# A fused audio block on one core: inputs loaded by pairs, activation tables requested ahead, filler matmuls, and new instruction orders

### What does this kernel compute?

```python
def tower(x):                                  # x: (8, 375, 128)
    # token block
    h = silu(conv1(x, w_compress) + b)         # 128 -> 64
    h = silu(conv3(h, w_main) + b)             # 64 -> 64, width 3
    h = conv1(h, w_expand) + b                 # 64 -> 128
    y = layer_norm(h + x) * g + b
    ff = gelu(y @ w_ff1.T + b) @ w_ff2.T + b   # 128 -> 64 -> 128
    y = layer_norm(ff + y) * g + b
    h = max_over_3_tokens(y)                   # 373 tokens
    # attention
    n = layernorm(h)
    h = h + softmax((n @ Wq + bq) * scale @ (n @ Wk + bk).T) @ n
    # experts
    n = layernorm(h)
    w, idx = top2(softmax(relu(n @ gw1 + gb1) @ gw2 + gb2))
    w = softmax(w)
    return h + sum_e combine(w, idx)[:, e] * (gelu(n @ we1[e] + be1[e]) @ we2[e] + be2[e])
```

### What was edited?

- The inputs x and xt are loaded with one DMA for each pair of batches in place of one for each batch, and x of a pair follows its xt. The bias row `row_be` is loaded from ScalarE's queue. `wq` and `wk` are still loaded after all of xt and two pairs of x.
- Ahead of the first piece that needs another table (Silu, Gelu, Exp), ScalarE runs an activation of one element with that function, at the point where it arrives there, before it waits for the piece's input.
- TensorE gets six filler pieces `w.0` to `w.5` of 5, 2, 1, 4, 2 and 1 matmuls of `ident` with `ident`, whose results nothing reads, and its wait for `wc` moves from before the list to a1.
- The second feed-forward product a6, which was issued for both batches of a pair at once, is issued for each batch by itself, with the same matmuls.
- All order strings and PSUM bank numbers are new. In TensorE's, the pieces before b1.0 are the same but for the fillers; behind the last L2 stand 32 D1 and 17 D2 pieces (before: 33 and 17).

```diff
@@ PE_ORDER @@
-a1.0:0 a1.1:1 a2.0:0 a2.1:2 a2.2:1 a2.3:3 a3.0:2 a3.1:0 a1.2:1 a3.2:3 a3.3:4 a1.3:5 a2.4:2 a2.5:1 bf.0:5 a2.6:0
-a2.7:6 a4.0:5 a3.4:1 a4.1:0 a3.5:2 a5.0:0 a6.0:0 a6.1:4 a4.2:1 a4.3:3 a3.6:6 a3.7:5 a5.1:3 a4.4:1 a7.0:0 a6.2:1
-a7.1:2 a6.3:0 a4.5:6 hr.0:2 hr.1:6 a5.2:4 a4.6:3 a7.2:1 a6.4:6 a7.3:0 a6.5:3 b1.0:0 b1.1:1 bq.0:0 bk.0:5 bq.1:1
-bk.1:4 sc0.0:5 sc1.0:1 a4.7:4 sc2.0:6 sc0.1:0 sc1.1:3 sc2.1:5 a7.4:1 pt0.0:6 pt1.0:2 pt2.0:0 a5.3:1 at.0:0
-pt0.1:5 pt1.1:3 hr.2:6 a6.6:1 pt2.1:2 a7.5:4 a6.7:7 at.1:5 h1.0:6 hr.3:3 D1.0:6 D1.1:4 b1.2:0 D1.2:5 D1.3:4
-D1.4:3 bq.2:0 bk.2:4 D1.5:3 h1.1:5 a7.6:0 sc0.2:1 g1.0:5 sc1.2:0 b1.3:3 g2.0:5 sc2.2:7 bq.3:3 bk.3:5 a7.7:0
...
+w.0:1 a1.0:0 w.1:1 a2.0:0 a2.1:1 a1.1:2 a3.0:1 a3.1:0 a2.2:2 a2.3:3 a1.2:4 a3.2:3 a3.3:1 a2.4:4 a2.5:2 a1.3:0
+bf.0:4 a4.0:2 a3.4:5 a2.6:0 a2.7:6 a4.1:4 a3.5:3 a5.0:4 w.2:7 a4.2:1 a3.6:6 a6.0:4 a6.1:5 a4.3:1 a3.7:0 a5.1:1
+a4.4:2 w.3:7 a7.0:4 a6.2:3 a7.1:5 a6.3:2 w.4:7 a4.5:5 hr.0:4 hr.1:6 a4.6:1 w.5:7 a5.2:4 a7.2:3 a6.4:4 a7.3:3
+a6.5:1 b1.0:0 b1.1:3 bq.0:0 bk.0:3 bq.1:2 bk.1:0 sc0.0:3 sc1.0:2 sc2.0:0 sc0.1:6 sc1.1:5 sc2.1:3 pt0.0:0 pt1.0:2
+pt2.0:4 a4.7:6 a7.4:0 a7.5:1 at.0:4 a5.3:1 hr.2:3 pt0.1:0 pt1.1:5 pt2.1:6 a6.6:1 at.1:3 hr.3:0 h1.0:6 a6.7:4
+D1.0:6 b1.2:3 D1.1:5 D1.2:6 bq.2:3 bk.2:0 h1.1:5 a7.6:1 D1.3:3 sc0.2:5 g1.0:6 b1.3:0 D1.4:4 sc1.2:1 bq.3:0
...
@@ DVE_ORDER @@
-a3.0 a3.1 bf.0 l1.1 a3.2 a3.3 l1.2 a3.4 a6.0 a6.1 a3.5 a4.4 l2.1 a3.6 mp.0 a6.2 a6.3 hr.0 hr.1 a4.6 a3.7 l3.0
-mp.1 a6.4 a6.5 bq.0 be1.0 bk.1 sc0.0 l2.5 sc1.0 sc2.0 sc0.1 sc1.1 sc2.1 a4.7 pt0.0 at.0 pt1.1 pt0.1 hr.2 a6.6
-a6.7 at.1 mp.2 hr.3 l4.1 bq.2 bk.2 h1.1 a7.6 sc0.2 l2.7 sc1.2 b1.3 g2.0 sc2.2 g3.0 sc0.3 sc1.3 sc2.3 a7.7 cw.0
...
+a3.0 a3.1 l1.0 a3.2 bf.0 a4.0 a3.3 l1.2 a3.4 l1.3 a4.2 a6.0 a6.1 l1.4 a3.5 a4.4 a3.6 a6.2 mp.0 a6.3 a4.5 hr.0
+hr.1 a7.2 a3.7 l3.1 mp.1 a6.4 a6.5 l1.7 sc0.0 sc1.0 sc2.0 sc0.1 l2.4 l2.5 sc1.1 sc2.1 a7.4 be1.0 at.0 pt0.1 hr.2
+a6.6 at.1 a6.7 hr.3 l4.1 mp.2 l3.3 sc0.2 a7.6 b1.3 sc1.2 sc2.2 bk.3 a7.7 g2.0 sc0.3 sc1.3 sc2.3 pt0.2 pt1.2 g3.0
...
@@ ACT_ORDER @@
-a1.0 a1.1 a2.0 a2.1 a2.2 a2.3 a1.2 a1.3 a2.4 l1.0 a2.5 a2.6 a4.0 a2.7 a4.1 a5.0 l1.3 a4.2 a4.3 l1.4 a5.1 l2.0
-a7.0 a7.1 l1.5 a4.5 l1.6 hr.0 a5.2 hr.1 l2.2 l2.3 a7.2 a7.3 l3.1 b1.0 b1.1 l1.7 bk.0 bq.1 l2.4 sc0.0 sc1.0 sc2.0
-sc0.1 a7.4 pt1.0 pt2.0 sc1.1 sc2.1 a5.3 pt2.1 a7.5 hr.2 l4.0 h1.0 l3.2 dg.0 dg.1 hr.3 dg.2 b1.2 dg.3 dg.4 l2.6
...
+a1.0 a2.0 a2.1 a1.1 a2.2 a2.3 a1.2 a2.4 a2.5 a1.3 l1.1 a2.6 a2.7 a4.1 a5.0 a4.3 a5.1 l2.0 l2.1 a7.0 a7.1 l1.5
+l1.6 hr.0 l2.2 hr.1 a5.2 l2.3 a4.6 l3.0 a7.3 b1.0 b1.1 bq.0 bk.0 bq.1 bk.1 sc0.0 sc1.0 sc2.0 sc0.1 pt0.0 pt1.0
+pt2.0 a4.7 sc1.1 sc2.1 a7.5 a5.3 pt1.1 pt2.1 hr.2 l4.0 h1.0 l3.2 hr.3 dg.0 b1.2 l2.6 dg.1 bq.2 bk.2 h1.1 dg.2
...
@@ POOL_ORDER @@
-xb.0 xb.1 xb.2 p1.0 p1.1 xb.3 xb.4 xb.5 p1.2 p1.3 xb.6 p1.4 p2.0 p2.1 p1.5 xb.7 p1.6 p2.2 p2.3 p3.0 p3.1 p1.7
...
+xb.0 xb.1 xb.2 xb.3 p1.0 p1.1 p1.2 xb.4 xb.5 p1.3 xb.6 xb.7 p1.4 p2.0 p2.1 p1.5 p1.6 p2.2 p2.3 p3.0 p3.1 p1.7
...
@@ below the orders @@
+WARM = (5, 2, 1, 4, 2, 1)
...
+        tiny = sb("tiny", [1, len(ACT_ORDER.split())])
...
-            def load_xt(b):
-                sp.dma_start(xt_sb[:, b, :], xt[:, b, :]).then_inc(s_xt[b // 2], 16)
-
-            def load_x(b):
-                sp.dma_start(x_sb[:, b, :], x[b].rearrange("(p j) d -> p (j d)", j=NJ)).then_inc(s_x[b // 2], 16)
+            def load_xt(q):
+                sp.dma_start(xt_sb[:, 2 * q:2 * q + 2, :], xt[:, 2 * q:2 * q + 2, :]).then_inc(s_xt[q], 16)
+
+            def load_x(q):
+                sp.dma_start(x_sb[:, 2 * q:2 * q + 2, :],
+                             x[2 * q:2 * q + 2].rearrange("b (p j) d -> p b (j d)", j=NJ)).then_inc(s_x[q], 16)
 
             sp.dma_start(wc_p[:], wc).then_inc(S["wc"], 16)
-            for b in range(4):
-                load_xt(b)
-            for b in range(2):
-                load_x(b)
-            sp.dma_start(row_be[:], b_rows[:, 0:D].broadcast_to([P, D])).then_inc(S["rows"], 16)
-            for b in range(4, B):
-                load_xt(b)
+            for q in range(2):
+                load_xt(q)
+                load_x(q)
+            load_xt(2)
             sp.dma_start(wf1_p[:], wf1).then_inc(S["wmid"], 16)
             for s in range(2):
                 sp.dma_start(wf2_d[HALF[s], :], wf2).then_inc(S["wmid"], 16)
-            for b in range(2, 4):
-                load_x(b)
-            for dst, src in ((bias128, b128), (wq_sb, wq), (wk_sb, wk)):
+            sp.dma_start(bias128[:], b128).then_inc(S["wmid"], 16)
+            load_xt(3)
+            for dst, src in ((wq_sb, wq), (wk_sb, wk)):
                 sp.dma_start(dst[:], src).then_inc(S["wmid"], 16)
-            for b in range(4, B):
-                load_x(b)
+            for q in range(2, Q):
+                load_x(q)
             sp.dma_start(gw1_p[:], gw1).then_inc(S["wt"], 16)
             for s in range(2):
                 sp.dma_start(gw2_p[HALF[s], s, :], gw2).then_inc(S["wt"], 16)
@@ -470,7 +472,7 @@
                         pool.tensor_tensor(nmr[i][:, n % 2, :], mv[i][:, n % 2, :, 0], nrs[i][:], ALU.mult)\
                             .then_inc(s_nmr[i], 1)
                 if name == "xb":
-                    pool.wait_ge(s_x[n // 2], 32)
+                    pool.wait_ge(s_x[n // 2], 16)
...
             for s in range(2):
                 act.dma_start(bias64[HALF[s], 0:4], b64).then_inc(S["b64"], 16)
+            act.dma_start(row_be[:], b_rows[:, 0:D].broadcast_to([P, D])).then_inc(S["rows"], 16)
             for s in range(2):
                 act.dma_start(wm_d[HALF[s], :, :], wm).then_inc(S["wm"], 16)
             for s in range(2):
@@ -527,7 +530,16 @@
                                           scale=rstd[i][:, n % 2, j:j + 1])
                 return last
 
+            tables = {ACT.Silu: ("a1", "a2"), ACT.Gelu: ("a5", "dg", "gl"), ACT.Exp: ("sc0", "sc1", "sc2", "g2")}
+            table, loaded = None, 0
+            act.wait_ge(S["b64"], 32)
             for name, n in pieces(ACT_ORDER):
+
+                for kind, names in tables.items():
+                    if name in names and kind != table:
+                        table = kind
+                        act.activation(tiny[:, loaded:loaded + 1], bias64[0:1, 0:1], kind)
+                        loaded += 1
                 if (name, n) == ("a5", 0):
 
                     act.wait_ge(S["wmid"], 16 * 6)
@@ -947,11 +959,16 @@
 
             pe.wait_ge(S["ident"], 4)
             pe.wait_ge(S["pad"], 3)
-            pe.wait_ge(S["wc"], 16)
             for name, n in pieces(PE_ORDER):
                 b, s = n // 2, n % 2
+                if name == "w":
+
+                    f = claim(name, n)
+                    for _ in range(WARM[n]):
+                        pe.matmul(f[:, 0:D], ident[:], ident[:], start=True, stop=True)
                 if name == "a1":
-                    pe.wait_ge(s_xt[n], 32)
+                    pe.wait_ge(S["wc"], 16)
+                    pe.wait_ge(s_xt[n], 16)
                     f = claim(name, n, ("hc1", n + 1))
                     for s in range(2):
                         last = pe.matmul(f[HALF[s], 0:T], wc_p[:], xt_sb[:, 2 * n + s, :], start=True, stop=True)
@@ -1002,17 +1019,15 @@
                     for s in range(2):
                         last = pe.matmul(f[HALF[s], 0:T], wf1_p[:], y_t[:, 2 * n + s, :], start=True, stop=True)
                     last.then_inc(S["a5"], 1)
-                if name == "a6" and s == 1:
+                if name == "a6":
                     wait(pe, "f1", b + 1)
-                    fs = [claim(name, n - 1, nth("n2", n - 1)), claim(name, n, nth("n2", n))]
+                    f = claim(name, n, nth("n2", n))
                     for j in range(NJ):
-                        for i in range(2):
-                            pe.matmul(fs[i][0:P, j * D:(j + 1) * D], f1[HALF[i], b % 2, j * P:(j + 1) * P],
-                                      wf2_d[HALF[i], :], start=True, stop=False)
-                        for i in range(2):
-                            last = pe.matmul(fs[i][0:P, j * D:(j + 1) * D], y_t[:, n - 1 + i, j * P:(j + 1) * P], ident[:],
-                                             start=False, stop=True)
-                    last.then_inc(S["a6"], 2)
+                        pe.matmul(f[0:P, j * D:(j + 1) * D], f1[HALF[s], b % 2, j * P:(j + 1) * P], wf2_d[HALF[s], :],
+                                  start=True, stop=False)
+                        last = pe.matmul(f[0:P, j * D:(j + 1) * D], y_t[:, n, j * P:(j + 1) * P], ident[:],
+                                         start=False, stop=True)
+                    last.then_inc(S["a6"], 1)
                 if name == "a7":
                     wait_nth(pe, "n2", n)
                     f = claim(name, n, nth("y2", n))
```

(47 more changed lines are left out.)

17 lines of the change are left out of this document (13 added, 4 removed).

### Where does the old version spend its time?

How to read it: one execution, slowest core, us unless ns; L and a number is a source line. 1 busy time by engine, 2 the same in 40 slices (tenths; PEclk the granted TensorE clock), 3 DMA queues, 4 the chain that set the end, 5 groups by cost and what they waited for, 6 DMA issues and landing times.

```text
span 264.1 us, 5282 instructions
## 1 busy us (share of the span) xinstructions
PE 238.9 (90%) x1604; PEld 184.9 (70%) x1604; DVE 155.0 (59%) x644; ACT 149.8 (57%) x307; POOL 120.8 (46%) x204
## 2 busy tenths in 40 slices
...
GB/s 141 187 141 231 273 414 419 420 422 418 278 2 0 0 1 2 1 2 21 30 43 58 23 48 42 129 122 151 235 290 236 120 41 72 44 73 87 61 50 58
...
## 3 DMA queue, kind: packets, MB, share of 16 engines
...
HBM read 10.28 MB, written 21.28 MB: 120 GB/s over the span
## 4 chain that ended last, share of the span: by engine, by line
PE 67%; POOL 11%; DMA 5%; issue 5%; ACT 3%; SPq 3%; DVE 2%; POOLq 1%; DVEq 0%; ACTq 0%
POOL yg L507 9%; PE PS L1119 8%; PE PS L1126 8%; PE PS L1151 7%; PE PS L1142 7%; PE PS L1062 6%; PE PS L1044 6%; PE PS L944 4%; PE PS L1013 4%; DMA x_sb<-in_x 3%; PE PS L1051 3%; PE PS L1010 2%; PE PS L1034 2%; PE PS L1038 2%; ACT n L526 2%
## 5 line engine op out<-in xcount | busy, mean ns | idle before, releaser
L631 ACT ACTIVATE gd<-PS,bias 128x373 f32<-128x373 f32 x64 | 35.4, 573 | 23.1 <-PE PS L1119 21.3
L1126 PEld LDWEIGHTS PS<-w_all,gd 128*125 128x125 f32 x384 | 44.7, 187 | 4.3 <-issue 1.1
L1126 PE MATMUL PS<-w_all,gd 128*125 128x128 f32 x384 | 46.3, 274 | 0.0
L1119 PE MATMUL PS<-xt_sb,w_all 128*128 128x373 f32 x128 | 45.7, 483 | 0.3 <-ACT xt_sb L611 0.3
L486 POOL DMA_INDIRECT xs<-xn,pos_x x24 | 28.7, 1194 | 22.5 <-DVE pos_x L844 15.9
L507 POOL DMA_INDIRECT yg<-ys,pos_x x24 | 29.2, 1218 | 19.9 <-issue 19.9
L871 DVE SCALAR_TENSOR_TENSOR x_sb<-PS,comb,x_sb 125x128 f32<-125x128 f32 x84 | 24.3, 345 | 15.3 <-PE PS L1126 14.2
L1119 PEld LDWEIGHTS PS<-xt_sb,w_all 128*128 128x128 f32 x128 | 21.8, 190 | 11.7 <-issue 2.8
L461 POOL TENSOR_TENSOR ve<-mv,eps 125x3 f32<-125x3 f32 x32 | 7.0, 218 | 49.3 <-DVE mv L667 49.1
L463 POOL TENSOR_TENSOR rstd<-ve,mhalf 125x3 f32<-125x3 f32 x32 | 27.6, 863 | 2.5
L1062 PEld LDWEIGHTS PS<-xn,prob_t 125*125 125x125 f32 (+1 forms) x144 | 16.7, 187 | 1.3 <-DVE prob_t L778 0.6
...
...
## 6 DMA issues: line engine op xcount, KB each, us to landing
...
```

Of the source, the lines that this page charges most:

```text
L631: act.activation(gd[:, k % GD, c, 0:TP], of("D1", n)[:, 0:TP], ACT.Gelu, bias=bias128[:, 2 + k % E * HC + c:3 + k % E * HC + c]).then_inc( ...
L1119: pe.matmul(f[:, 0:TP], w_all[:, k % E, c * 128:(c + 1) * 128], x32[:, DENSE[k // E], 0:TP], start=True, stop=True).then_inc(S["D1"], 1)
L1126: last = pe.matmul(f[0:P, j * D:(j + 1) * D], gd[:, n % GD, c, OFF[j]:OFF[j] + P], w_all[:, n % E, H + c * D:H + (c + 1) * D], start=(c == ...
```

### How fast was the old version?

| | before |
|---|---|
| median of 3 timed executions | 266.28 us (265.94 to 266.38) |
| the profiled execution: its time, its span | 266.06 us, 264.1 us |
| busy: TensorE (PE) | 238.9 us, 90% |
| busy: VectorE (DVE) | 155.0 us, 59% |
| busy: ScalarE (ACT) | 149.8 us, 57% |
| busy: GpSimd (POOL) | 120.8 us, 46% |
| mean granted clock of TensorE | 0.955 |

### Faster or slower?

The changed kernel took 259.93 us in the median of four executions (257.09 to 262.29), against 266.11 us (265.61 to 266.38) before: 6.2 us less. The profile shown is that of the execution of 261.44 us.

A forecast was written before the change was run, and what follows sets the result against it. TensorE was taken to bound the kernel from about 60 us on, so gains lie before that: 8 us of waits + 3 us of clock - 1 us for fillers = 10 us, predicting 256.3 us, range 250.0 to 262.5 us.

The forecast's parts named there:

- the first 60 us: Head of the kernel: TensorE idle for 19.5 us in all, clock 0.66 and 0.81 in the second and third stretch.
- 8 us for waits: Head: first residual sum 4 us sooner, second x pair 3 us more, table load of 1.28 us; about 8 us.
- 3 us for the clock: First 60 us: fewer gaps keep the clock up; 3 us counted of 7.7 us of lost speed.
- 1 us of cost: TensorE's fillers: they cost little, as most stand in gaps; 1 us.
- 4 us sooner for the first residual sum: Head, VectorE's 13.2 us wait: bias row on ScalarE's queue and x right behind xt bring the sum 4 us sooner.
- 3 for the second pair: Ahead of the first reciprocal root, GpSimd's 3.4 us wait for the second x pair: loaded earlier, 3 us more.
- the load of 1.28 us moves into a wait: Head, on the way to the first reciprocal root: the table load of 1.28 us moves into a wait.
- inside the 8 us: Splitting a6 moves statistics forward by a product; its gain is counted within the 8 us of waits.
- the way to lose: Full stretch: new orders put late-waiting pieces ahead of ready ones; holes eat 10 us and 2 more, 268.5 us; slower 0.05.
- Transmission to the end: Dense stretch to end: the 10 us arrives unshortened, since the same work follows; gathers and TensorE in the tail hardly shrink.

### Why was the prediction right in the total and wrong in most of its terms?

256.3 us was forecast, in a range of 250.0 to 262.5 us; 259.93 us came. The direction, the place (the first 60 us) and the way to the end were right, and so were the two kinds of gain that were named, shorter waits of TensorE and a higher clock. The sizes were not. The forecast had 8 us for waits, 3 us for the clock and 1 us of cost. In the profiled executions TensorE stood still for 10.2 us less (25.2 to 15.0 us), lost 5.8 us less to the clock (9.0 to 3.2 us, an estimate from busy time and clock) and had 11.5 us more to do. The clock was counted too low and the added work far too low, and that the two errors offset each other in the total is luck.

**Main cause: TensorE lost 5.8 us less to a halved clock, while 10.2 us of closed holes paid for most of 11.5 us of added work.** The three make the 4.5 us by which the span of the profiled executions shrank, all of it won in the first 80 us. At full clock the balance is the same. With the convolution's weights loaded first the changed kernel took 258.26 us in its profiled execution at a clock of 0.998; it stood still for 14.9 us, lost nothing and worked for 241.5 us, which makes 10.3 us of holes and 9.0 us of clock against 11.6 us of work, and a span shorter by 7.7 us. Of the holes, 3.7 us were only filled with filler work, so what the waits of useful work became shorter by is less than the 8 us forecast.

That the time follows the clock from one execution of a kernel to another is seen twice. In 45 executions of the kernel before, the clock lay between 0.941 and 0.960 and the time between 268.98 and 264.1 us, and a straight line gives 1.9 us for each 0.01 of clock; the changed kernel gives 2.4 us in its four executions (257.09 us at 0.997, 262.29 us at 0.981). From the median clock before, 0.951, to the changed kernel's 0.989 that would be 7.3 us, an estimate that goes beyond the clocks the kernel before ever had; 6.2 us were measured. Experiments moved both together: six filler pieces put into the kernel before, and nothing else, made it 2.5 us faster (263.39 us), and taking them out of the changed kernel made it 3.9 us slower in the median (263.84 us). There the one execution that kept the full clock took 257.59 us, no more than with the fillers, so, as far as one execution can show it, the fillers win by making a fall of the clock rarer and not otherwise.

The clock does not settle the time between two different kernels. With the second feed-forward product issued for both batches at its later place, the median was 265.70 us at a clock of 0.964 to 0.979, and TensorE stood still for 23.2 us; with nothing but the new orders it was 267.67 us, and 267.09 us at 0.961, where the kernel before took 264.65 us at 0.960. So holes and added work count beside the clock.

The Trainium skill, in "TensorE: Matmul & The Clock Gate", section "What's actually happening", says that the throttled state of 1.2 GHz is the default and that activity releases it to 2.4 GHz. The traces agree in part. In the kernel before, TensorE was busy for 2.31 of the 6 us from 18 to 24 us, and its clock was 0.61 from 21 to 24 us and 0.50 from 24 to 27 us; the same kernel with fillers had 1.00 from 40 to 60 us, where it had 0.81 without. But its first 6 us read 1.00 with TensorE busy for 1.52 us, and in the kernel before with the feed-forward product split and nothing else, the clock stayed at 0.50 from 60 to 75 us with TensorE busy for 14.96 us. So being busy did not by itself bring the clock back at once, and what decides it is left open by these runs. Filler work was forecast as a cost of 1 us. It is 6.3 us of busy time, of which 3.7 us lie in the two waits at the start.

**Loads: 4 us sooner for the first residual sum.** The first sum of x, bias row and convolution was to start 4 us sooner once the bias row came sooner. This step failed, for a reason the trace of the kernel before shows: the sum has two inputs, and the other one, TensorE's third convolution, ended at 13.98 us, 0.3 us ahead of the sum's start at 14.30 us. Only that much was to be had. And the other input became later: the sum started at 17.37 us. GpSimd could add the bias row from 10.92 us on, before from 13.17 us, but the second of the two 48 KB loads of the second convolution's weights landed 8.74 us after its issue, and TensorE stood 4.54 us for it. The large loads of x and xt now filled the DMA engines (busy share 1.02 from 6 to 12 us), and the bias row stood ahead of the weights in their queue; no run separates the two. The early second pair of x closed a later hole in exchange: with the old loads in the changed kernel TensorE was busy for 1.33 of the 6 us from 18 to 24 us, and with the new loads for 5.55 us. The kernel with the old loads took 260.14 us, so in the medians the loads are worth 0.2 us, where 7 us were put down (4 for the first sum, 3 for the second pair); with four executions each, and the full clock in two of the changed kernel's alone, some 2 us for the loads are not excluded.

**Tables: the load of 1.28 us moves into a wait.** Half right. The first feed-forward activation started 0.64 us after its product's end in place of 1.40 us. No run isolated this part over the whole kernel.

**Splitting the second feed-forward product (a6) "inside the 8 us".** The step missed what it costs. For both batches together, the two 64-row products read different halves of the rows and ran at once; one group took 1.05 us, against 2 x 0.82 us when each batch is issued by itself, which is 7.1 us more work in all at full clock. In the kernel before, the split alone made it 13.3 us slower (279.48 us): at half clock the difference of a group is 2.86 against 1.87 us, and the time lost to the clock grew from 9.0 to 20.2 us (estimate). In the changed kernel no gain or loss of it is shown: with the pair back together, and issued early, the time was 261.08 us; TensorE had 8.6 us less to do in the profiles, and more holes. With the pair issued late it was 265.70 us, so the place in the order counted for more than the form. The split's 7.1 us and the fillers' 6.3 us are the added work that the forecast had at 1 us. The Trainium skill, in "TensorEngine Tiling (Array Packing)", section "Key Properties", says that tiles of the array "can execute LdWeights and Matmul in parallel", and that changing the tiling mode drains the engine. The trace agrees with the first: four records of the 64-row product took 0.49 us for the pair and two took 0.48 us for one batch. Whether a drain adds to it can't be told apart here.

**Orders.** The prediction gave them no term but named them as the way to lose. Alone they were 1.8 us slower than the kernel before (267.67 us). Fillers, tables and the split on top of them, with the old loads still, gave 260.14 us; old orders with fillers alone gave 263.39 us. No run had the new orders with the fillers alone, so whether the orders gain in that company, and how the rest is shared between them, tables and split, stays open, and so does what an earlier second convolution would bring: weights loaded first only moved the wait to the biases (259.47 us).

**Transmission to the end.** Right. The last product of the sparse blocks moved by 4.5 us (212.9 to 208.4 us), and the profile's span by 4.5 us.
